# Reordering the loads and copies ahead of an attention kernel's first unit

**Trace summary.** One profiled execution on the slowest core, in us unless ns is written; L12 is line 12 of the kernel. 1 busy time (PEld: TensorE's weight loads), 2 busy tenths in 40 slices (PEclk: granted clock), 3 DMA queues, 4 the chain that ended last, 5 costly groups with the idle time before them and its releaser, 6 DMA issues. The chain is left out here.

```text
span 944.2 us, 51097 instructions
## 1 busy us (share of the span) xinstructions
PE 858.5 (91%) x22497; PEld 684.9 (73%) x22497; DVE 738.0 (78%) x1128; ACT 742.5 (79%) x1446; POOL 416.1 (44%) x692
## 2 busy tenths in 40 slices
PE   5668999999999999999999999999999999999833
PEld 2425989798988786688987775788977776788623
DVE  3449988798988886888988877888988877888177
ACT  3625989898988888888988888888988878888621
POOL 3371862111113645993323536893123636972111
PEclk9767999999999999999999999999999999999965
DMA  8831212111221221121121111111122111110000
GB/s 242 241 98 35 57 53 58 47 56 53 58 51 53 54 55 32 50 54 48 56 63 52 44 49 50 37 50 55 54 65 55 52 43 41 51 49 13 14 0 11
DMA packets 38989, 54.34 MB, mean 58 GB/s; under 512 B 8936, under 2 KB 30376, under 8 KB 38568
## 3 DMA queue, kind: packets, MB, share of 16 engines
q1 hardware_dynamic: 35856, 48.86, 18.5%
q10 hardware_dynamic: 2912, 2.22, 0.9%
HBM read 45.02 MB, written 5.77 MB: 54 GB/s over the span
## 5 line engine op out<-in xcount | busy, mean ns | idle before, releaser
L948 ACT ACTIVATE et<-banks 128x512 f32<-128x512 f32 x1088 | 635.8, 601 | 64.8 <-PE banks L769 7.3
L769 PE MATMUL banks<-qst,kst 98*32 98x384 bf16 (+3 forms) x4864 | 454.9, 348 | 3.0 <-ACT et L948 2.9
L1095 DVE CUSTOM_DVE_ANT_0 masked_scores<-banks,strip 128x1024 bf16<-128x1024 f32 x272 | 332.2, 1222 | 83.7 <-PE banks L720 70.5
L808 PE MATMUL banks<-et,vst 128*32 128x128 f32 x8704 | 371.5, 272 | 11.3 <-ACT o_raw L967 11.0
L1100 DVE TENSOR_REDUCE mx<-banks 128x1 f32<-128x1024 f32 x240 | 293.6, 1223 | 58.6 <-PE banks L714 32.9
L808 PEld LDWEIGHTS banks<-et,vst 128*32 128x32 f32 x8704 | 284.2, 109 | 49.4 <-ACT et L948 16.4
L769 PEld LDWEIGHTS banks<-qst,kst 98*32 98x32 bf16 x4864 | 190.3, 96 | 47.3 <-ACT et L948 17.4
L714 PE MATMUL banks<-kst,qst 96*32 96x512 bf16 (+12 forms) x2560 | 205.8, 340 | 15.0 <-DVE mx L1095 7.5
L720 PE MATMUL banks<-kst,qst 96*32 96x512 bf16 (+10 forms) x2496 | 205.9, 348 | 3.2 <-DVE mx L1100 2.9
L1341 POOL TENSOR_SCALAR_AFFINE_SELECT et<-et 128x512 f32<-128x512 f32 x64 | 40.8, 638 | 284.1 <-ACT et L948 283.3
L714 PEld LDWEIGHTS banks<-kst,qst 96*32 96x32 bf16 x2560 | 92.5, 97 | 39.2 <-DVE mx L1095 15.4
(11 more groups left out here) (175 smaller groups left out, 828.7 us busy)
## 6 DMA issues: line engine op xcount, KB each, us to landing
kst<-parts_k SPq DMA_DIRECT2D x128, 96.0 KB
kst<-parts_k SPq DMA_DIRECT2D x128, 64.0 KB
qst<-parts_q SPq DMA_DIRECT2D x128, 48.0 KB
kst<-parts_k SPq DMA_DIRECT2D x128, 32.0 KB
qst<-parts_q SPq DMA_DIRECT2D x128, 32.0 KB
parts_q<-prt SPq DMA_DIRECT2D x21, 128.0 KB, 4.5
turn_sb<-turn SPq DMA_DIRECT2D x8, 256.0 KB, 8.7
qst<-parts_q SPq DMA_DIRECT2D x128, 16.0 KB
```

The source lines that it names most:

```text
L769: ins = pe.matmul(o[32 * g:32 * g + 32, cols], kst[0:STACK_ROWS, r, v, j], qst[0:STACK_ROWS, r, v, cols], start=(cols.start == 0), stop=(c ...
L808: ins = pe.matmul(pv_bank[32 * x:32 * x + 32, out_cols], vst[:, u % 3, jb, :], et[:, g, 128 * x:128 * x + 128], start=(p == 0), stop=(p == T),
L948: act.activation(et[:, n % ETS, :], piece(m), ACT.Exp, scale=SCALE).then_inc(piece_taken, 1)
L1095: dve.tensor_tensor_reduce(out=masked_scores[:, e % SLOTS, :], in0=slot(e), in1=strip[:, at:at + 1024], scale=1.0, scalar=-3.0e38, op0=ALU ...
```

**Old kernel.**

- median of 3 runs: 946.73 us (945.13 to 948.12)
- profiled execution: its own time: 945.91 us
- profiled execution: span: 944.2 us
- granted TensorE clock, mean: 0.959 of full
- TensorE busy: 858.5 us (91%)
- DVE, ScalarE, GpSimd busy: 738.0, 742.5, 416.1 us
- DMA queue of SyncE: 48.86 MB, 18.5% of 16 engines' span

**Task.**

```
scores = (Q K^T + u K^T + rel_shift(Q r^T + v r^T)) / sqrt(8)     # per head, 2048 x 2048
x = layernorm(x + softmax(scores) V Wo + bo)
x = layernorm(x + fp4(silu(fp4(x) Wg^T) * (fp4(x) Wu^T)) Wd^T)
```

**Patch.** The turn blocks get a third buffer, so that all but the last are issued at the start. Only the first stack's fixed rows are loaded ahead of the parts; those of stacks 1 to 3 follow the parts of the first two chunks. The first stack's keys are loaded as soon as the key parts are written, ahead of the last chunk's query parts in SyncE's order; its queries are loaded by ScalarE when the first three chunks' query parts are written. Token copies are shared: even tokens on ScalarE, odd ones on DVE. xb and borow are loaded by ScalarE at the start of the second block, ahead of the weights, instead of at the start of the first, and GpSimd adds them by blocks of four tiles in units 2, 6, 10 and 14. The next key's products and their reduction go by blocks of four tiles too: block 0 in unit 0, the others in units 3 to 12, and GpSimd makes block 0's products as its first work in the second block.

```
-                            sp.dma_start(turn[:, c % 2, n, :], src).then_inc(in_turn[c], 16)
+                            sp.dma_start(turn[:, c % 3, n, :], src).then_inc(in_turn[c], 16)
...
-                    for r in range(STACKS):
-                        sp.dma_start(kst[TYPE_ROWS:STACK_ROWS, r, :, :], a["key_stack"]).then_inc(fixed_in, 16)
+                    load_turn(2)
+                    sp.wait_ge(turned, 2)
+                    load_turn(3)
+                    load_fixed(sp, a, 0, kst, stack_in[0])
                     for c in range(4):
+                        at = slice(512 * c, 512 * c + 512)
+                        sp.wait_ge(lo_done[KK], c + 1)
+                        sp.dma_start(part_k[:, :, at].rearrange("k p s -> p k s"), prt[:, KK, :, at]) \
+                            .then_inc(parts_out[KK], 16)
+                        if c == 3:
+                            sp.wait_ge(parts_out[KK], 64)
+                            load_keys(sp, part_k, 0, kst, stack_in[0])
+                        for n in (QU, RA):
+                            sp.wait_ge(lo_done[n], c + 1 + (n == RA))
+                            c1 = S + (n == RA) if c == 3 else 512 * c + 512
+                            for p in range(3):
+                                sp.dma_start(part_q[n, :, p, :, 512 * c:c1], prt[:, n, p, 512 * c:c1]) \
+                                    .then_inc(parts_out[n], 16)
                         if c < 2:
-                            sp.wait_ge(turned, 2 * c + 2)
-                            load_turn(c + 2)
...
+                            for r in range(c + 1, 2 * c + 2):
+                                load_fixed(sp, a, r, kst, stack_in[r])
-                    load_stack(sp, part_k, part_q, 0, qst, kst, stack_in[0])
+                    sp.wait_ge(parts_out[QU], 192)
+                    sp.wait_ge(parts_out[RA], 192)
...
                     # ScalarE, first block
-                    act.dma_start(xb[:], a["L0_attn_x"]...).then_inc(xb_in, 16)
-                    act.dma_start(borow[:], a["L0_attn_bo"]...).then_inc(xb_in, 16)
...
-                            by_token(2 * c - 1)
-                    for t in range(6, T):
+                    act.wait_ge(parts_out[QU], 144)
+                    act.wait_ge(parts_out[RA], 144)
+                    load_queries(act, part_q, 0, qst, stack_in[0])
+                    for t in range(6, T, 2):
                         by_token(t)
...
                     # DVE, first block
+                        if c >= 1:
+                            by_token(2 * c - 1)
+                    for t in range(7, T, 2):
+                        by_token(t)
...
                 # ScalarE, second block
+                act.dma_start(xb[:], a["L0_attn_x"]...).then_inc(xb_in, 16)
+                act.dma_start(borow[:], a["L0_attn_bo"]...).then_inc(xb_in, 16)
                 act.wait_ge(w_pad, 1)
...
                 # DVE, second block
                 for i in range(EXTRA):
                     max_half(0, i)
-                dve.wait_ge(nat_z, 1)
-                z = mx[:, :, :, 3]
-                dve.tensor_reduce(z..., zprod..., AX.X, ALU.add).then_inc(z_sum, 1)
-                dve.wait_ge(z_sum, 1)
-                dve.tensor_tensor(z, z, no_next..., ALU.add).then_inc(z_done, 1)
-                dve.wait_ge(z_done, 1)
+                next_score(0)
                 max_extra(0)
...
+                        if i == 4 and u in (4, 8, 12):
+                            next_score(u // 4)
...
                 # GpSimd, second block
+                def next_parts(b):
+                    t = slice(TILES * b, TILES * b + TILES)
+                    pool.tensor_tensor(natq[:, t, 0, :], natq[:, t, 0, :], urow..., ALU.add).then_inc(nat_q, 1)
+                    pool.wait_ge(nat_q, b + 1)
+                    pool.tensor_tensor(zprod[:, t, :], natq[:, t, 0, :], natq[:, t, 1, :], ALU.mult).then_inc(nat_z, 1)
+
+                next_parts(0)
                 pool.memset(shared[:, W_COLS:2 * W_COLS], 0.0).then_inc(w_pad, 1)
...
+                        if i == 1 and u in (3, 7, 11):
+                            next_parts((u + 1) // 4)
+                        if i == 1 and u in (2, 6, 10, 14):
+                            pool.wait_ge(xb_in, 32)
+                            t = slice(u - 2, u + 2)
+                            pool.tensor_tensor(xb[:, t, :], xb[:, t, :], borow..., ALU.add).then_inc(xb_biased, 1)
```

More of the change, by code:

```diff
@@ L100, in wide, with load_keys @@
     return ap.rearrange("p (n o) -> p n o", o=1).to_broadcast([shape[0], shape[1], n])
-def load_stack(sp, part_k, part_q, u, qst, kst, loaded):
-    r, h, q0 = u % STACKS, u % H, QB * (u // H)
+def load_keys(sp, part_k, u, kst, loaded):
+    r, h = u % STACKS, u % H
     rows = slice(h * DK, h * DK + DK)
@@ L111, in load_stack, with load_queries @@
             sp.dma_start(kst[at:at + n * DK, r, v, :], src).then_inc(loaded, 16)
+def load_queries(sp, part_q, u, qst, loaded):
+    r, h, q0 = u % STACKS, u % H, QB * (u // H)
     for kind in (QU, RA):
@@ L118, in load_stack, with load_fixed @@
             sp.dma_start(qst[at:at + n * DK, r, :, :], src).then_inc(loaded, 16)
+def load_stack(sp, part_k, part_q, u, qst, kst, loaded):
+    load_keys(sp, part_k, u, kst, loaded)
+    load_queries(sp, part_q, u, qst, loaded)
+def load_fixed(sp, a, r, kst, loaded):
+    sp.dma_start(kst[TYPE_ROWS:STACK_ROWS, r, :, :], a["key_stack"]).then_inc(loaded, 16)
 def program(nc, a, out):
@@ L157, in program @@
         nat_done = sem("nat_done")
-        nat_taken = sem("nat_taken")
+        nat_taken = [sem(f"nat_taken{n}") for n in range(2)]
         turned = sem("turned")
@@ L168, in program @@
         strip_clear = sem("strip_clear")
-        fixed_in = sem("fixed_in")
         with ExitStack() as pre:
@@ L179, in program @@
             bias = sbp("bias", [128, 3], F32)
-            turn = sbp("turn_sb", [128, 2, 2, 512], F32)
+            turn = sbp("turn_sb", [128, 3, 2, 512], F32)
             val = sbp("val", [128, 3, 2, 512], F32)
@@ L206, in _ @@
                             load_turn(c)
-                    for r in range(STACKS):
-                        sp.dma_start(kst[TYPE_ROWS:STACK_ROWS, r, :, :], a["key_stack"]).then_inc(fixed_in, 16)
+                    load_turn(2)
+                    sp.wait_ge(turned, 2)
+                    load_turn(3)
+                    load_fixed(sp, a, 0, kst, stack_in[0])
                     for c in range(4):
-                        if c < 2:
-                            sp.wait_ge(turned, 2 * c + 2)
-                            load_turn(c + 2)
[L214 to L222, removed]
@@ L223, in _ @@
-                    for n in (KK, QU, RA):
-                        sp.wait_ge(parts_out[n], 64 if n == KK else 192)
-                    load_stack(sp, part_k, part_q, 0, qst, kst, stack_in[0])
+                        at = slice(512 * c, 512 * c + 512)
[5 more added lines that the diff above has]
+                            load_keys(sp, part_k, 0, kst, stack_in[0])
@@ L231, in by_token @@
                         if t >= 2:
-                            pe.wait_ge(nat_taken, t - 1)
+                            pe.wait_ge(nat_taken[t % 2], t // 2)
                         both = banks[:, 6 + t % 2, :].rearrange("p (k n c) -> p k n c", k=2, n=2)
@@ L269, in _ @@
                                   .to_broadcast([128, C])).then_inc(in_rest, 16)
[L270 to L273, removed]
                     def by_token(t):
                         act.wait_ge(nat_done, t + 1)
-                        act.copy(natq[:, t, :, :].rearrange("p n c -> p (n c)"), banks[:, 6 + t % 2, 0:256])
-                        act.copy(natv[:, t, :, :].rearrange("p n c -> p (n c)"), banks[:, 6 + t % 2, 256:512]) \
-                            .then_inc(nat_taken, 1)
+                        act.copy(natq[:, t, :, :].rearrange("p n c -> p (n c)"), banks[:, 6, 0:256])
+                        act.copy(natv[:, t, :, :].rearrange("p n c -> p (n c)"), banks[:, 6, 256:512]) \
+                            .then_inc(nat_taken[0], 1)
                     for c in range(4):
@@ L299, in _, with by_token @@
                 def _(dve):
+                    def by_token(t):
+                        dve.wait_ge(nat_done, t + 1)
+                        dve.tensor_copy(natq[:, t, :, :].rearrange("p n c -> p (n c)"), banks[:, 7, 0:256])
+                        dve.tensor_copy(natv[:, t, :, :].rearrange("p n c -> p (n c)"), banks[:, 7, 256:512]) \
+                            .then_inc(nat_taken[1], 1)
                     dve.memset(prt[:, RA, :, S:S + 1], 0.0).then_inc(lo_done[RA], 1)
@@ L307, in _ @@
                         dve.wait_ge(in_turn[c], 32)
-                        dve.scalar_tensor_tensor(term[:, 0, :], q, bias[:, 1:2], turn[:, c % 2, 0, :],
+                        dve.scalar_tensor_tensor(term[:, 0, :], q, bias[:, 1:2], turn[:, c % 3, 0, :],
```

(57 more changed lines are left out.)

**Forecast.** TensorE bounds the kernel from about 80 us on, so only the start's chain of waits gains: 5.5 plus 2.2 is 7.7 us, of which the weights let 2.5 reach the end, giving 944.2 us, range 940.0 to 948.0.

**After the run.** About level: a run takes 0.35% more time than it did.

| | before | changed |
|---|---|---|
| median | 946.73 us (7 runs, 945.13 to 949.48) | 950.22 us (7 runs, 948.40 to 951.83) |
| ratio, 95% interval | | 1.0035 [1.0023, 1.0047] |
| profiled execution's time, span | 945.91, 944.2 us | 950.31, 948.6 us |
| TensorE, DVE, ScalarE, GpSimd busy | 858.5, 738.0, 742.5, 416.1 us | 856.9, 742.7, 739.2, 417.5 us |
| granted TensorE clock, mean | 0.959 | 0.956 |

What follows compares the result with a forecast made beforehand.

Steps and rivals of the forecast that it cites:

- under 2 us of slack: At the start, ScalarE copies the first extra scores only behind the weights; the extra maximum has under 2 us of slack.
- The way to the slower side: At the start, xb holds the weights to 73 us, first unit's maximum 5.5 us later, 952 us; slower by over 0.3%: 0.09.
- the size given to the wait for the weights: Ahead of the first extra scores' copy: weights expected at 66 to 67 us, against 67.40 before.
- the first block's end put near 52: First block: ends only when the last query parts have landed, estimated near 52 us, against about 53.2 before.
- unit 0's reduction shrinks to a quarter: First unit on DVE: the next key's reduction, 2.28 and 0.61 us, shrinks to a quarter, saving another 2.2 us.
- the first score comes 5.5 us sooner: End of the first block: both stacks are there, so TensorE starts near 52.5 instead of 57.99, 5.5 us sooner.
- where I had counted on 2: First block: DVE's 3.60 us wait goes, two token copies give about 1.4 back; last parts come some 2 us sooner.
- the 7.7 us that I expected without a new limit: Whole start: sum of the earlier first score, 5.5 us, and the shorter reduction, 2.2 us, if nothing new limits.
- the later reductions on DVE cost nothing: Later units: three later reductions on DVE cost nothing that shows.

**Why the prediction was wrong.**

The prediction was 944.2 us, 2.5 us faster; measured were 950.22 us, 3.5 us slower, outside the range of 940 to 948. Slower by over 0.3% had been given a chance of 0.09.

**The main cause.** In the changed kernel the feed-forward weights land 6.0 us later than before, at 73.39 instead of 67.40 us, and ScalarE's program copies unit 0's extra scores only behind its passes over them. The first unit's last maximum moves from 71.61 to 75.95, the first exponential from 78.51 to 82.85, and the span of the profiled execution by the same 4.4 us. With the wait for the weights moved behind that copy the kernel took 947.34 us, 0.9996 of the time before [0.9985, 1.0007], against 1.0035 for the change.

**Two things in the change keep the weights late, and each alone is enough.** The 1 MB of xb and borow (the layer's input and the bias added to it) ahead of them, and GpSimd padding their buffer (the memset of shared) only behind the next key's products. In the change they land 19.4 us behind the first block's end. Taking either out alone brought no time back: 950.51 us with xb back in the first block (the weights land 17.2 us behind the block's end), 952.21 with the padding first (18.7). With both taken out the weights land 13.9 us behind the block's end, as before (14.1), and the kernel takes 946.64 us, 0.9997 [0.9987, 1.0007].

**Why a padding that is late by 2.5 us matters that much.** With xb back in the first block and only the padding late, the last weight is issued 6.6 us behind the block's end, when SyncE has already begun the key loads of the third stack; before it was issued at 4.6, 1.7 us ahead of them. With the third stack's loads held until the weights were in, and the padding left late, the weights landed 13.2 instead of 17.2 us behind the block's end. So SyncE's loads hold up ScalarE's. The Trainium skill, "DMA: Bandwidth & Descriptors", section "Issuing engines are not separate DMA queues", says that transfers of several issuing engines run on the same 16 DMA engines and interleave; the run with the loads held agrees, with those 4 us.

The issues of xb and borow delay the last weight in the same way: with the padding first and xb still ahead it was issued 6.5 us behind the block's end, 0.4 us ahead of the third stack's first key load. This can explain why either alone is enough. In flight the megabyte seems to add to it: among the kernels that do not hold the third stack and issue the last weight at 6.5 to 6.8 us, the weights land at 18.7 and 19.4 with xb ahead and at 17.2 without. No run held the third stack with xb ahead, so how much of xb's cost is the late issue and how much the megabyte in flight is not shown.

**The steps of the prediction, one by one.**

- That the weights are what the end hangs on, with under 2 us of slack, was right. The way to the slower side (xb holds the weights back to 73 us, 952 us in all) had the landing nearly right, 73.39 measured, but half of the mechanism: with xb out of the way the late padding alone kept them late. **The step that failed is the size given to the wait for the weights, 66 to 67 us.** With the first block's end put near 52 that is 14 to 15 us behind it, as good as the 14.1 of before, so the megabyte and the late padding were priced at under 1 us together; they cost 5.3 (19.4 measured), and the later block end 2 more. I counted the issues and not what else was in flight: SyncE's key loads of the third stack, with whose start the issue of the last weight now coincides (60.77 and 60.74 us).
- That unit 0's reduction shrinks to a quarter and saves 2.2 us was right: 0.68 us instead of 2.28 and 0.61. It bought nothing, since DVE then stood 11.09 us for the extra copy.
- That the first score comes 5.5 us sooner was too much: it came at 53.99 instead of 57.99, 4.0 us sooner. I put the first block's end near 52, when the last query parts have landed; it was 53.96. The key parts were ready some 4 us sooner, where I had counted on 2 (SyncE issued the last one at 35.63 instead of 39.58), but SyncE then waited for them to land and issued six key loads before the last query parts, at 44.53 instead of 41.07. Those had landed at 52.6, close to my 52; what I left out are the token copies. ScalarE stood 7.26 us at its wait for query parts and its loads of the first stack's queries, the token products stood with it, and DVE's last copy ended at 53.68. With the token copies moved ahead of those loads the last token was done at 48.8, but the query parts landed at 53.9 and the block ended at 54.39. So two limits lie within about 1 us of each other, and moving the token copies alone gained nothing.
- For the weights, the block's end counts and not the first score, since their loads start there. Moving xb alone, in the kernel before, ended the block at 50.23 instead of 53.28; the change made that same move and ended it at 53.96 (one profile each; the same first block scatters by 2.6 us). Of the 7.7 us that I expected without a new limit, little could reach the end even with the weights on time: with xb back and the padding first the last maximum came 16.4 us behind the block's end instead of 18.3, still released by the weights, so 1.9 us were gained there. The block itself ended at 55.85 in that profile, 2.6 us later than in the profile of before, and the time was that of before.
- That the later reductions on DVE cost nothing was right: from the first exponential to the end the spans are 865.7 and 865.8 us.

**The second limit.** With the wait for the weights moved away, unit 1's queries came next, at 71.41 us. It is xb that makes them late: with xb ahead of the weights in the second block they came 15.8 to 17.0 us behind the block's end (four profiles of the changed kernel and its variants), with xb elsewhere 13.2 to 13.6 (four profiles), and with xb back and the third stack held 12.5. So the key loads of the third stack account for about 1 us of it and the megabyte for 2 to 4.

**What stays open.** No run had a first block that ends sooner together with weights on time and xb out of the way, so what the change could give at best was not measured.

**What to carry to other kernels.**

A load that is "not needed for long" still takes its place in the transfers: a megabyte of it cost something wherever it was put. In the first block of the kernel before it cost 3 us of the block's end (one pair of profiles); ahead of the weights, 2 us of their landing where the padding was late anyway (19.4 against 17.2) and 5 where it was not (18.7 against 13.9); behind them, with the padding first, 4 us of the wait for unit 0's shift (949.87 us in all). Look at which small transfer is awaited next, on any queue, before moving a big one there. And when two causes each keep the same wait late, taking out one shows nothing: run the four combinations before you call either one innocent.

**What the runs showed of the hardware.**

In the changed kernel the weights land in a thin tail of traffic. These windows (us; busy time of each engine with its count of instructions, then the granted clock, the DMA share of 16 engines, and GB/s) are of the kernel before, and under them of the changed one:

```profile
68.00:72.00 4.00, 1.83 (x18) 0.14 (x8) 3.83 (x4) 1.82 (x3) 2.42 (x1) 0.50 0.13 50
```

```profile
72.00:76.00 4.00, 0.87 (x11) 0.00 (x0) 0.05 (x1) 2.43 (x3) 0.00 (x0) 0.50 0.13 51
```

Both show 4 us at a share of 0.13 and 50 to 51 GB/s, which is 0.13 x 16 = 2.1 engines' worth. In the changed kernel the weights land inside it, at 73.39; before they had landed ahead of it, at 67.40. So a load can still be under way when the queues look almost empty by the share. The Trainium skill, "DMA: Bandwidth & Descriptors", section "Why a DMA increments its semaphore by 16 and not by 1", says that a transfer is split over the largest number of engines, up to 16, that divides the slowest dimension of both sides; by that rule, as an estimate, the key loads with sources of three and two copies would use three and two engines. The share of 2.1 would fit, but no run here shows which engines carried what.

A DMA's issue can itself hold its engine: borow's took 6.10 us in the crowded first block of the kernel before and 2.03 us at the start of the changed kernel's second block, with xb just ahead of it both times.
